# Shared feed-forward: the down product with its operands exchanged, and its turned sum turned back once a chunk

**Trace summary.** How to read it: one execution, slowest core, us unless ns; L and a number is a source line. 1 busy time by engine, 2 the same in 40 slices (tenths; PEclk the granted TensorE clock), 3 DMA queues, 4 the chain that set the end, 5 groups by cost and what they waited for, 6 DMA issues and landing times. The chain is left out here.

```text
span 1755.6 us, 32537 instructions
## 1 busy us (share of the span) xinstructions
PE 1537.7 (88%) x12559; PEld 1057.9 (60%) x12618; DVE 944.1 (54%) x2533; ACT 718.7 (41%) x1923; POOL 487.8 (28%) x667
## 2 busy tenths in 40 slices
PE   5989999999859999999899999399399976599998
PEld 3545555555435666666588898388288876355554
DVE  5677777777636222222223333255355565687886
ACT  4667676667532222222122222122333322255665
POOL 2244334433231777500034444222100003000000
PEclk9999999999969999999989999655555555599999
DMA  5111011100023101000012222275332201000000
GB/s 165 56 32 31 19 33 31 32 20 7 13 105 128 52 15 51 3 1 0 28 51 85 81 67 66 86 239 167 74 95 77 77 11 38 1 19 19 20 19 25
DMA packets 110218, 93.79 MB, mean 53 GB/s; under 512 B 21048, under 2 KB 89060, under 8 KB 110064
## 3 DMA queue, kind: packets, MB, share of 16 engines
q1 hardware_dynamic: 103408, 81.10, 15.4%
q0 software_dynamic: 6656, 10.61, 1.9%
HBM read 53.99 MB, written 40.85 MB: 54 GB/s over the span
## 5 line engine op out<-in xcount | busy, mean ns | idle before, releaser
L993 DVE TENSOR_TENSOR hidden<-quad,silu 128x512 f32<-128x512 f32 x128 | 88.5, 692 | 219.4 <-ACT silu L902 219.1
L902 ACT ACTIVATE silu<-quad 128x512 f32<-128x512 f32 x128 | 76.4, 597 | 275.2 <-PE quad L1035 275.2
L1024 PEld LDWEIGHTS pair_s<-sd,hidden 128*128 128x128 f32 x1024 | 132.2, 191 | 66.5 <-issue 43.0
L741 PE MATMUL quad<-whhT,hT 128*128 128x384 f32 x384 | 153.4, 524 | 0.0
L1024 PE MATMUL pair_s<-sd,hidden 128*128 128x128 f32 x1024 | 136.8, 277 | 8.7 <-DVE hidden L993 8.7
L1034 PE MATMUL quad<-x2TR,sg 128*128 128x512 f32 x256 | 132.6, 600 | 8.8 <-DMA sd<-in_L_ffn_sd_dram 8.8
L1979 ACT ACTIVATE relu<-quad 128x512 bf16<-128x512 f32 x192 | 110.9, 593 | 65.1 <-PE quad L2172 32.9
L888 POOL DMA_INDIRECT dispatched<-x2R,scatterR x128 | 124.8, 975 | 42.7 <-issue 41.0
L1814 PEld LDWEIGHTS pair_s<-vaug,cmat 64*64 64x64 f32 x2048 | 113.9, 221 | 30.5 <-issue 30.5
L1035 PE MATMUL quad<-x2TR,su 128*128 128x512 f32 x256 | 131.6, 596 | 0.0
L1814 PE MATMUL pair_s<-vaug,cmat 64*64 64x17 f32 x2048 | 120.1, 266 | 8.3 <-issue 6.6
(11 more groups left out here) (316 smaller groups left out, 3141.5 us busy)
## 6 DMA issues: line engine op xcount, KB each, us to landing
choice_out<-clear SPq DMA_DIRECT2D x16, 512.0 KB, 11.3
ct<-in_ctx_dram SPq DMA_DIRECT2D x32, 256.0 KB, 3.0
gb<-choice_out SPq DMA_DIRECT2D x16, 512.0 KB, 4.0
dispatched<-x2TR SPq DMA_DIRECT2D x13, 400.0 KB, 4.9
xg<-dispatched SPq DMA_DIRECT2D x40, 130.0 KB, 2.2
pin<-in_ctx_dram SPq DMA_DIRECT2D x64, 64.0 KB, 2.4
xin<-in_x_dram SPq DMA_DIRECT2D x16, 256.0 KB, 2.8
xres<-in_x_dram SPq DMA_DIRECT2D x16, 256.0 KB, 2.9
```

The source lines that it names most:

```text
L741: nc.tensor.matmul(gates[:, j, P:4 * P], turned[:, j * P:(j + 1) * P], whhT[:], start=False, stop=False, skip_group_check=True)
L993: nc.vector.tensor_tensor(hidden[j % 2][:], up_bank[j % 2][:], silu[j % 2][:], ALU.mult).then_inc(s_hid, 1)
L1024: last = nc.tensor.matmul(down_bank[b][:, t * P:(t + 1) * P], hidden[j % 2][:, t * P:(t + 1) * P], sd[:, j, :], start=(j == 0 and t == 0), ...
```

**Starting point.**

| what | before |
|---|---|
| time, median of 3 runs | 1758.53 us (1756.19 to 1763.41) |
| the profiled execution: its own time / its span | 1757.32 us / 1755.6 us |
| granted TensorE clock, mean of the span | 0.866 |
| PE, DVE, ACT busy over the span | 88%, 54%, 41% |
| the changed stage: first to last down product | 525.8 to 870.5 us |
| PE busy in 700 to 743 us (about two chunks), granted clock | 41.96 of 43.00 us, 1.00 |
| DVE, ACT busy in 700 to 743 us | 12.25, 9.46 us |

**Computes.**

```python
# in _L0_ffn_ref(x, router_w, rg, ru, rd, sg, su, sd)
shared = jax.nn.silu(x @ sg) * (x @ su) @ sd
return shared + SCALE * routed.reshape(b, s, h)
```

**Change tried.** The down product exchanges its operands: the slice of `sd` becomes the weights, and `hidden` streams through it in one product of 512 columns instead of four of 128. Its sum then has the output width on the partitions and tokens along the free axis. After the chunk ScalarE copies that sum from PSUM to `outT` in SBUF (behind the silu of the next chunk's slice 0), TensorE turns its four tiles back into the same bank (behind the next chunk's slice 1), and VectorE adds them to `x1R` (behind the next chunk's slice 2). The last chunk's copy, turn and addition come at the end of the stage.

```diff
@@ -840,14 +840,16 @@
         s_home = sem("home_rows_ready"); s_tagged = sem("rows_tagged"); s_clear = sem("clear_ready")
         s_blank = lasting_sem("choice_rows_cleared")
         sg = sb("sg", [P, HS]); su = sb("su", [P, HS]); sd = sb("sd", [P, JS, D])
-        silu = two("silu", [P, W]); hidden = two("hidden", [P, W])
+        outT = two("outT", [P, W]); silu = two("silu", [P, W]); hidden = two("hidden", [P, W])
         s_b_const = sem("routing_constants"); s_b_v = sem("routing_steps"); s_ratio = sem("ratio_exponent")
         s_mask = sem("mask_ready"); s_rank = sem("ranks_in_expert"); s_idx = sem("rows_addressed")
         s_exp = sem("ratio_ready"); s_scat = lasting_sem("rows_dispatched"); s_sw = sem("shared_weights_loaded")
         s_gu = sem("gate_up_multiplied"); s_silu = sem("gate_activated"); s_hid = sem("hidden_ready")
-        s_down = sem("shared_out_multiplied"); s_add = sem("shared_out_added")
+        s_down = sem("shared_out_multiplied"); s_add = sem("shared_out_added"); s_outT = sem("shared_out_copied"); s_back = sem("shared_out_turned")
         gate_bank = [bank_r, bank_hn]; up_bank = [bank_xn, bank_z]; down_bank = bank_s
         RANKS, RANKED = 7, 8
+        TURNED_AT, ADDED, LAST_SHARED = 1, 2, CHUNKS - 1
+        back_bank = down_bank
         BLANKS = 2 * TOKENS // (2 * CT * P)
 
         with nc.Block() as block:
@@ -892,6 +894,11 @@
 
             @block.scalar
             def _(act):
+                def out_copied(c):
+                    act.wait_ge(s_down, c + 1)
+                    wait(act, s_back, c - 1)
+                    nc.scalar.activation(outT[c % 2][:], down_bank[c % 2][:], ACT.Identity).then_inc(s_outT, 1)
+
                 def shared(i, first):
                     for b in range(2):
                         for j in range(JS):
@@ -900,10 +907,13 @@
                                 nc.scalar.activation(ratio[:], ratio[:], ACT.Exp).then_inc(s_exp, 1)
                             act.wait_ge(s_gu, 2 * JS * i + JS * b + j + 1)
                             nc.scalar.activation(silu[j % 2][:], gate_bank[j % 2][:], ACT.Silu).then_inc(s_silu, 1)
+                            if j == 0 and 2 * i + b > 0:
+                                out_copied(2 * i + b - 1)
 
                 shared(0, True)
                 for i in range(1, PAIRS):
                     shared(i, False)
+                out_copied(LAST_SHARED)
 
             @block.vector
             def _(v):
@@ -983,7 +993,10 @@
                         nc.vector.memset(credit[:, 3:4], 0.0).then_inc(s_idx, 1)
 
                 nc.vector.memset(credit[:, 0:1], 0.0).then_inc(s_hid, 2)
-                nc.vector.memset(credit[:, 1:2], 0.0).then_inc(s_add, 2)
+                def out_added(c):
+                    x1c = x1R[:, c * CT:(c + 1) * CT, :].rearrange("p j d -> p (j d)")
+                    v.wait_ge(s_back, c + 1)
+                    nc.vector.tensor_tensor(x1c, back_bank[c % 2][:], x1c, ALU.add).then_inc(s_add, 1)
 
                 def shared(i, first):
                     for b in range(2):
@@ -994,13 +1007,13 @@
                                                     ALU.mult).then_inc(s_hid, 1)
                             if first:
                                 routing(JS * b + j)
-                        x1c = x1R[:, bass.ds(c * CT, CT), :].rearrange("p j d -> p (j d)")
-                        v.wait_ge(s_down, 2 * i + b + 1)
-                        nc.vector.tensor_tensor(x1c, down_bank[b][:], x1c, ALU.add).then_inc(s_add, 1)
+                            if j == ADDED and c > 0:
+                                out_added(c - 1)
 
                 shared(0, True)
                 for i in range(1, PAIRS):
                     shared(i, False)
+                out_added(LAST_SHARED)
 
             @block.tensor
             def _(pe):
@@ -1011,6 +1024,12 @@
                     nc.tensor.matmul(bank_t[0][:], before[:], flat, start=True, stop=True)
                     nc.tensor.matmul(bank_t[1][:], ones_bf[:], flat, start=True, stop=True).then_inc(s_rank, 1)
 
+                def out_turned(c):
+                    pe.wait_ge(s_outT, c + 1)
+                    for t in range(CT):
+                        last = nc.tensor.transpose(back_bank[c % 2][:, t * P:(t + 1) * P], outT[c % 2][:, t * P:(t + 1) * P], identity[:])
+                    last.then_inc(s_back, 1)
+
                 def shared(i, first):
                     for b in range(2):
                         c = 2 * i + b
@@ -1019,11 +1038,8 @@
                         def down(j):
                             pe.wait_ge(s_hid, 2 * JS * i + JS * b + j + 3)
                             if j == 0:
-                                pe.wait_ge(s_add, c + 1)
-                            for t in range(CT):
-                                last = nc.tensor.matmul(down_bank[b][:, t * P:(t + 1) * P], hidden[j % 2][:, t * P:(t + 1) * P],
-                                                        sd[:, j, :], start=(j == 0 and t == 0), stop=(j == JS - 1),
-                                                        skip_group_check=True)
+                                wait(pe, s_add, c - 1)
+                            last = nc.tensor.matmul(down_bank[b][:], sd[:, j, :], hidden[j % 2][:], start=(j == 0), stop=(j == JS - 1))
                             if j == JS - 1:
                                 last.then_inc(s_down, 1)
 
@@ -1036,12 +1052,15 @@
                                              stop=True).then_inc(s_gu, 1)
                             if j >= 1:
                                 down(j - 1)
+                            if j == TURNED_AT and c > 0:
+                                out_turned(c - 1)
                         down(JS - 1)
 
                 pe.wait_ge(s_sw, 48)
                 shared(0, True)
                 for i in range(1, PAIRS):
                     shared(i, False)
+                out_turned(LAST_SHARED)
 
         end_phase()
         phase.append(ctx.enter_context(ExitStack()))
```

**Outcome.** About level: a run takes 0.3% more time than it did.

| | before | after |
|---|---|---|
| time, median of 20 runs each | 1758.74 us (1755.32 to 1765.96) | 1763.87 us (1759.43 to 1772.84) |
| ratio to before, 95% interval | | 1.003 (1.0016 to 1.0043) |
| the profiled execution: its own time / its span | 1757.32 / 1755.6 us | 1768.10 / 1766.3 us |
| granted TensorE clock, mean of the span | 0.866 | 0.864 |
| PE, DVE, ACT busy over the span | 88%, 54%, 41% | 88%, 53%, 41% |

The kernel became slower by 0.3%, by the interval 2.8 to 7.6 us. The profiled execution after is one of the longer of its twenty (1768.10 us against a median of 1763.87 us), so its span must not be subtracted from that of before as a whole; the changed stage must be looked at alone. It grew by 4.1 us.

The account below looks back on a forecast made before the run. The prediction took TensorE to bound the stage and summed -3.4 us (shorter down products), +7.0 us (transposes) and +1.3 us (stage end) to +4.9 us, or 1763 us, with 1757 to 1769 us for 8 in 10.

Parts of the forecast that it names:

- sum of +4.9 us: Whole kernel: -3.4 us saved on down products, +7.0 us for transposes, +1.3 us at the stage's end; 1763 us, 0.3% slower.
- TensorE's sequence bounds the stage: In the changed stage, TensorE's groups follow without a gap; only a chunk's last down product waits, 0.52 us, for VectorE's hidden tile.
- What the exchange removes: Down product on TensorE: 0.86 us instead of 0.89 us, 0.03 us less each, 3.4 us over 16 chunks.
- the saving just ahead of a chunk's last down product goes into its wait: At each chunk's end on TensorE, one saving of 0.03 us is lost in the wait, so seven of eight count.
- What the turning adds: In TensorE's queue, four f32 transposes a chunk cost 0.44 us, paid in full: 7.0 us over 16 chunks.
- 1.3 us at the end of the stage: After the last chunk, copy and turn come before the addition and the barrier, adding about 1.3 us.
- ScalarE's copy and VectorE's addition fall into slack: Except in the last chunk, the copy of about 0.6 us and the moved addition of 0.69 us fall into slack.
- The way to the other side: Changed stage saves 11 us less 1.3 us, 1749 us; held unlikely, chance 0.05 for faster by over 0.5%.
- other stages only shift: Outside the changed stage, the other stages should only shift; no size was given.

**Why the prediction was right.**

The change makes the kernel slower because TensorE never waits inside a chunk of this stage, and in TensorE's own sequence the change adds more than it takes away. With the exchange of operands alone the stage fell from 351.0 to 347.2 us; with the turning back alone it rose to 358.8 us; with both it was 355.1 us, 4.1 us more. The kernel was measured at 1763.87 us, 1.003 of before (1.0016 to 1.0043); 1763 us was predicted, from a sum of +4.9 us. That the medians lie 5.1 us apart, so near to the sum, is partly luck: the interval runs from 2.8 to 7.6 us, and in the stage, where the sum was worked out, the traces show 4.1 us. The sum was 0.8 us too high there, in two terms told below.

- That TensorE's sequence bounds the stage was right. Its products follow without a gap but for one wait at the end of each chunk, and 0.44 us of transposes put into the sequence lengthened a chunk by just that, from 21.67 to 22.10 us.
- What the exchange removes was sized nearly right. One product of 512 columns holds TensorE for 0.86 us, four of 128 columns for 0.89 us. The forecast took 7 x 0.03 = 0.21 us a chunk, 3.4 us in all; with the exchange alone a chunk fell by 0.25 us (21.67 to 21.42 us) and the stage by 3.8 us. The difference is mostly rounding: 0.25 us over seven products is 0.035 us each. The step that the saving just ahead of a chunk's last down product goes into its wait was right too: with the exchange the wait rose from 0.52 to 0.56 us.
- What the turning adds was mis-sized a little. The forecast counted sixteen turns of 0.44 us, 7.0 us, and then 1.3 us at the end of the stage, which holds the sixteenth turn a second time. The turning alone cost 7.8 us, not 8.3 us: fifteen turns, 6.6 us, and the end. A record of a transpose lasts 273 ns, but four in a row cost 0.44 us, 0.11 us each, since they overlap; the granted clock is 1.00 over two chunks with their transposes. The Trainium skill, page "TensorE: Matmul & The Clock Gate", Part 4, gives a 128 x 128 transpose in bf16 about 275 ns in one kernel's context. A record of the f32 transpose here lasts as long, but that is not what each of several in a row costs.
- That ScalarE's copy and VectorE's addition fall into slack, but for the last chunk, was right. In the chunk the copy ends 0.63 us before the next silu starts and the addition over 1 us before VectorE's next product. At the end of the stage, from the last down product to the last addition, it took 2.51 us instead of 1.19 us, and with the last chunk alone in the old form 1.20 us again.
- The way to the other side, 1749 us, needed the exchanged product to escape the wait at the end of a chunk, or the weight load that is exposed there, and the transposes to hide. None of it happened. The wait is for the same `hidden` tile, 0.56 us. The load, though its `sd` was long there, started only when that wait ended, and this product held TensorE for 0.97 us, 0.11 us longer than the others. The transposes stand in the queue of the engine that sets the pace.
- That other stages only shift could not be read from the two first traces: the one after the change was also 3.4 us longer ahead of the stage and 3.4 us in the experts' stage. Over six traces, two of them of the unchanged kernel, these stretches took 511.2 to 514.6 us and 228.9 to 234.2 us. With fifteen of the sixteen chunks changed they were as short as before (511.4 and 228.9 us), and the unchanged kernel moved by 2.0 and 1.5 us by itself. That the change adds nothing there is thus likely and not shown; the measured times leave from -1.3 to +3.5 us outside the stage.

**What to carry to other kernels.**

Before weight loads are saved by exchanging operands, compare the distance between starts, not the busy time of the loads: here 86 us less of weight loading went with a gain of 3.8 us, since the loads ran under the products. Turning a layout back on the engine that sets the pace was paid in full here, even four transposes of 0.11 us each, and the last chunk paid for the chain of copy and turn ahead of its addition, 1.3 us. When a change is worth a few microseconds, compare its stage between traces, and take a second trace of the unchanged kernel before anything is read into the others.

**What the runs showed of the hardware that was not expected.**

Stages that no edit touched differed between traces by more than half of what the change cost: 511.2 to 514.6 us ahead of the stage, and 228.9 to 234.2 us in the experts' stage, with mean granted clocks from 0.99 in a trace of 229.6 us to 0.97 in one of 234.2 us. The order is not strict (0.98 stands beside 228.9 us and beside 231.7 us), so a part of the spread has another cause, which these runs do not show.

The clock also makes a smaller difference at the start of the stage. Here are the first and the second gate product, two records each, in the timeline of PE before the change and then after it:

```profile
520.44 2.07 PE L1034 MATMUL quad<-x2TR,sg 128*128 128x512 f32 x2 [8.77 <-DMA sd<-in_L_ffn_sd_dram]
...
524.01 1.53 PE L1034 MATMUL quad<-x2TR,sg 128*128 128x512 f32 x2
```

```profile
523.61 2.07 PE L1050 MATMUL quad<-x2TR,sg 128*128 128x512 f32 x2 [8.97 <-DMA sd<-in_L_ffn_sd_dram]
...
527.18 1.41 PE L1050 MATMUL quad<-x2TR,sg 128*128 128x512 f32 x2
```

After some 9 us without work the first product takes 2.07 us, twice what one takes later (1.02 us), at a granted clock of 0.50, the lower of its two levels (1.2 and 2.4 GHz); the second falls across the rise, at 1.53 us in one trace (granted 0.63 over 1.4 us) and 1.41 us in the other (0.73), and from the first down product on 1.00 is granted in both. In the trace of the kernel with its last chunk in the old form the second gate product takes 1.75 us. So the stage of a single trace is uncertain by a few tenths of a microsecond, against the 4.1 us of the change. The Trainium skill, page "TensorE: Matmul & The Clock Gate", Part 1, says that the point of this transition varies from run to run; the traces agree.
